# Softplus and du in turns of the decays' PSUM ring, and a new order of work on four engines

### What does this kernel compute?

```python
dt = softplus(einsum('blr,ir->bli', ts, dt_proj_w) + dt_proj_b)
A = -exp(A_log)
dA = exp(dt[..., None] * A)               # the decays
dBx = (dt * uT)[..., None] * Bm[:, :, None, :]
h = a2 * h + b2                           # scan over l with dA, dBx
y = einsum('blin,bln->bli', h, Cm) + D * uT
...
weights = softmax(x @ router_w.T)         # 8 experts, the best 2 are kept
```

### Which lines change?

Softplus and du are made in PSUM: each quarter of the channels takes a turn of its own in the ring of two decay banks, ahead of steps 0, 6, 22 and 36, so that the ring has 68 turns per group. ScalarE writes `1 + e` into the bank, VectorE makes the four steps there, and ScalarE copies the finished step sizes from PSUM to `delta` in SBUF. The logarithm goes to a tile of its own. The router's logits are shifted and exponentiated in PSUM, one small copy becomes a reduce, and the gates' last step uses a scalar operand. The calls stand in a new order on GpSimd, ScalarE, TensorE and VectorE; of that the diff below shows ScalarE's Softplus, Silu and logarithm calls among the decays, and VectorE's Softplus steps.

```diff
+    SOFT_AT = (0, 6, 22, 36)
...
-        tmp = sb("tmp", [P, 4 * NT])
+        lnv = sb("lnv", [P, 4 * NT])
...
+        ring_of = []
+        for s0 in range(SG):
+            ring_of += [("soft", q) for q in range(NQ) if SOFT_AT[q] == s0] + [("step", s0)]
+
+        def bank(kind, n):
+
+            return ring_of.index((kind, n)) % DAR
+
+        def bank_before(kind, n):
+
+            k = ring_of.index((kind, n)) - DAR
+            return ring_of[k][0], ring_of[k][1], k < 0
...
+            def bank_free(g, kind, n):
+
+                k, m, old = bank_before(kind, n)
+                at = g - 1 if old else g
+                if k == "soft":
+                    reached(act, dt_done, at * NQ + m + 1)
+                    return True
+                if m in DVE_C:
+                    reached(act, hcd_done, at * NDC + dvc(m + 1))
+                    return True
+                reached(act, h_done, H0 + at * SG + m + 1)
+                return False
...
-                if (s - DAR) % SG in DVE_C:
-
-                    reached(act, hcd_done, g * NDC + dvc(s - DAR + 1) if s >= DAR else (g - 1) * NDC + dvc(s - DAR + SG + 1))
-                    nc.scalar.copy(ps[:, s % DAR, :].rearrange("p (k t) -> p k t", t=T)[:, :, 0:1],
+                if bank_free(g, "step", s):
+                    nc.scalar.copy(ps[:, bank("step", s), :].rearrange("p (k t) -> p k t", t=T)[:, :, 0:1],
...
-                act.wait_ge(h_done, g * SG + s + 1)
...
-            def soft_one(g, h):
-
+            def soft_one(g, q):
+
+                act.wait_ge(sp_exp, g * 2 + q // 2 + 1)
+                bank_free(g, "soft", q)
+                nc.scalar.activation(ps[:, bank("soft", q), :], soft[:, (q % 2) * 2 * NT:(q % 2 + 1) * 2 * NT],
+                                     ACT.Identity, bias=1.0).then_inc(sp_one, 1)
+
+            def soft_back(g, q):
+                act.wait_ge(du_done, g * NQ + q + 1)
+                nc.scalar.copy(delta[:, 2 * q:2 * q + 2, :].rearrange("p a t -> p (a t)"), ps[:, bank("soft", q), :]).then_inc(dt_done, 1)
+
+            def soft_ln(g, h):
                 pp = g * 2 + h
                 act.wait_ge(sp_exp, pp + 1)
-                reached(act, sp_d, pp * 2)
-                nc.scalar.activation(tmp[:], soft[:], ACT.Identity, bias=1.0).then_inc(sp_one, 1)
-
-            def soft_ln(g, h):
-                pp = g * 2 + h
-                act.wait_ge(sp_c, pp * 2 + 2)
-                nc.scalar.activation(soft[:], soft[:], ACT.Ln, bias=1.0).then_inc(sp_ln, 1)
+                reached(act, sp_e, pp * 2)
+                nc.scalar.activation(lnv[:], soft[:], ACT.Ln, bias=1.0).then_inc(sp_ln, 1)
...
-                nc.scalar.activation(small[:, 24:24 + GB * NE], small[:, 24:24 + GB * NE], ACT.Exp).then_inc(lexp_done, 1)
+                nc.scalar.activation(ps[:, PS_ATT + 3, 0:GB * NE], ps[:, PS_ATT + 3, 0:GB * NE], ACT.Exp).then_inc(lexp_done, 1)
...
+                    soft_exp(g, 1)
+                    decays(g, 20)
                     soft_ln(g, 1)
-                    decays(g, 19)
...
+                    y_back(g, 0)
+                    soft_one(g, 2)
+                    gate_silu(g, 1)
                     decays(g, 21)
...
+                    decays(g, 22)
+                    soft_back(g, 2)
+                    decays(g, 23)
...
                 if nxt:
                     u_silu(j, 0)
                     tap3(j, 2)
-                if cur:
-                    gate_silu(g, 1)
-                if nxt:
                     u_silu(j, 1)
...
+                    gate_silu(j, 0)
+                    u_silu(j, 2)
+                if cur:
+                    decays(g, 45)
...
+                    decays(g, 50)
+                if nxt:
+                    u_silu(j, 3)
...
-                if nxt:
-                    u_silu(j, 2)
-                    gate_silu(j, 0)
-                    u_silu(j, 3)
...
+                acc = ps[:, bank("soft", q), :]
                 if s == 1:
 
-                    dve.wait_ge(sp_one, pp + 1)
-                    nc.vector.scalar_tensor_tensor(tmp[:, at], tmp[:, at], 1.0, soft[:, at], ALU.subtract, ALU.subtract).then_inc(sp_c, 1)
+                    dve.wait_ge(sp_one, pq + 1)
+                    nc.vector.scalar_tensor_tensor(acc, acc, 1.0, soft[:, at], ALU.subtract, ALU.subtract).then_inc(sp_c, 1)
...
-                    nc.vector.scalar_tensor_tensor(z, z, 0.0, tmp[:, at], ALU.max, ALU.subtract).then_inc(sp_d, 1)
+                    nc.vector.scalar_tensor_tensor(acc, z, 0.0, acc, ALU.max, ALU.subtract).then_inc(sp_d, 1)
...
-                    nc.vector.tensor_tensor(z, z, soft[:, at], ALU.add).then_inc(dt_done, 1)
+                    nc.vector.tensor_tensor(acc, acc, lnv[:, at], ALU.add).then_inc(sp_e, 1)
...
-                    nc.vector.tensor_tensor(du[:, q % 2, :], z, u[:, 2 * q:2 * q + 2, :].rearrange("p a t -> p (a t)"),
+                    nc.vector.tensor_tensor(du[:, q % 2, :], acc, u[:, 2 * q:2 * q + 2, :].rearrange("p a t -> p (a t)"),
...
-                nc.vector.tensor_copy(two[:, :, 0:2], top[:, :, 0:2]).then_inc(small_done, 1)
+                nc.vector.tensor_reduce(two[:, :, 0:2], top[:, :, 0:2].rearrange("p b (e o) -> p b e o", o=1),
+                                        AX.X, ALU.max).then_inc(small_done, 1)
...
-                    last = nc.vector.tensor_tensor(g_rep[:, b], wide(wt[:, b, 0:NE]), wide(left[:, b, 0:NE]), ALU.subtract)
+                    last = nc.vector.scalar_tensor_tensor(g_rep[:, b], wide(ex[:, b, :]), rtot[:, b:b + 1], wide(left[:, b, 0:NE]),
+                                                          ALU.mult, ALU.subtract)
...
+                    scan(g, 5)
+                    soft_step(1, g, 1)
+                    soft_step(2, g, 1)
+                    soft_step(3, g, 1)
                     soft_step(4, g, 1)
```

More of the change, by code:

```diff
@@ L376, in iteration @@
                 if cur:
+                    times_b(g, 20)
+                    times_c(g, 16)
+                    times_b(g, 21)
+                    times_c(g, 18)
+                    times_b(g, 22)
+                    times_c(g, 19)
+                    times_b(g, 23)
+                    times_c(g, 21)
+                    times_b(g, 24)
+                    times_b(g, 25)
+                    times_b(g, 26)
+                    times_c(g, 22)
                     times_b(g, 27)
                     times_b(g, 28)
-                    times_c(g, 24)
                     times_b(g, 29)
                     times_b(g, 30)
+                    times_c(g, 24)
+                    times_b(g, 31)
+                    times_b(g, 32)
+                    times_b(g, 33)
                     times_c(g, 26)
                     times_c(g, 27)
-                    times_b(g, 31)
                     times_c(g, 29)
-                    times_b(g, 32)
+                    times_b(g, 34)
                     times_c(g, 30)
-                    times_b(g, 33)
-                    times_b(g, 34)
                     times_b(g, 35)
-                    times_c(g, 32)
                     times_b(g, 36)
                     times_b(g, 37)
+                    times_c(g, 32)
+                    times_c(g, 34)
+                    times_c(g, 35)
                     times_b(g, 38)
-                    times_c(g, 34)
                     times_b(g, 39)
-                    times_c(g, 35)
+                    times_b(g, 40)
+                    times_b(g, 41)
                     times_c(g, 37)
                     times_c(g, 38)
-                    times_b(g, 40)
-                    times_b(g, 41)
                     times_b(g, 42)
+                    times_c(g, 40)
                     times_b(g, 43)
@@ L658, in iteration @@
                 if cur:
-                    decays(g, 4)
-                    gate_raw(g, 3)
-                    decays(g, 5)
+                    decays(g, 2)
+                    step_size(g, 3)
+                    decays(g, 3)
                 if p2:
@@ L664, in iteration @@
                 if cur:
-                    decays(g, 6)
+                    decays(g, 4)
+                if p2:
+                    experts_norm(g - 2, 1)
+                if cur:
+                    decays(g, 5)
                 if nxt:
                     total(j, 1)
+                if cur:
+                    soft_one(g, 1)
+                    gate_raw(g, 3)
+                if p2:
+                    experts_x(g - 2, 0)
+                if cur:
+                    decays(g, 6)
                 if p1:
                     y_back(g - 1, 7)
-                if cur:
-                    decays(g, 7)
                 if p2:
-                    experts_norm(g - 2, 1)
+                    experts_x(g - 2, 1)
                 if nxt:
@@ L676, in iteration @@
                 if cur:
-                    decays(g, 8)
-                    decays(g, 9)
-                    soft_one(g, 1)
+                    soft_back(g, 1)
+                    decays(g, 7)
```

(254 more changed lines are left out.)

388 lines of the change are left out of this document (151 added, 237 removed).

### Where does the old version spend its time?

The page is one execution under the profiler, slowest core; times in us unless marked ns, Lnnn a source line. Parts: engine busy times, 40 slices in busy tenths (PEclk is TensorE's granted clock), DMA queues, the critical chain, the costliest instruction groups (busy, mean ns, idle before and its releaser), DMA issues.

```text
span 5138.5 us, 143326 instructions
## 1 busy us (share of the span) xinstructions
PE 4659.6 (91%) x52548; PEld 3356.2 (65%) x52548; DVE 4631.4 (90%) x6051; ACT 4216.9 (82%) x8962; POOL 4395.1 (86%) x3467
## 2 busy tenths in 40 slices
PE   4799999999999999999999999999999999999986
PEld 3566666666666766666666666666666666666653
DVE  3899999999999999999999999999999999999962
ACT  3788888888888888888888888888888888888862
POOL 2988998988898988999988998898889898889870
PEclk8899999999999999999999999999999999999986
DMA  3212222212222211222221222221222221222200
GB/s 120 77 41 71 69 76 79 80 47 69 74 75 76 80 62 54 75 73 76 79 80 37 79 69 80 79 80 40 77 69 75 80 80 49 67 73 72 67 10 11
DMA packets 119316, 350.46 MB, mean 68 GB/s; under 512 B 18688, under 2 KB 19456, under 8 KB 118528
## 3 DMA queue, kind: packets, MB, share of 16 engines
q1 hardware_dynamic: 118656, 341.51, 20.2%
HBM read 323.64 MB, written 17.83 MB: 66 GB/s over the span
## 4 chain that ended last, share of the span: by engine, by line
PE 44%; issue 16%; POOL 16%; DVE 12%; ACT 11%; POOLq 0%; DVEq 0%; ACTq 0%; DMA 0%
POOL ring L306 10%; PE ps L1162 8%; PE ps L1114 6%; POOL ring L315 5%; PE ps L1182 5%; PE ps L1058 4%; PE ps L1069 3%; PE ps L1030 3%; DVE nmax L1520 3%; DVE ring L1498 3%; ACT ps L474 2%; PE ps L1005 2%; ACT probs_mem L628 2%; DVE hc L1601 2%; PE ps L1094 2%
## 5 line engine op out<-in xcount | busy, mean ns | idle before, releaser
L306 POOL TENSOR_TENSOR ring<-du,bc 128x512 f32<-128x512 f32 x2048 | 2640.6, 1309 | 374.6 <-PE ps L1114 276.8
L315 POOL TENSOR_TENSOR ring<-ring,bc 128x512 f32<-128x512 f32 x1280 | 1715.4, 1350 | 185.6 <-DVE ring L1498 180.2
L474 ACT ACTIVATE ps<-delta,a_neg 128x254 f32<-128x254 f32 x4096 | 1767.6, 469 | 114.7 <-DVE ring L1498 103.5
L1498 DVE TENSOR_TENSOR_SCAN ring<-ps,ring 128x512 f32<-128x512 f32 x1280 | 1536.2, 1211 | 45.6 <-ACT ps L474 30.8
L1114 PE MATMUL ps<-ident,ring 128*128 128x128 f32 x8192 | 1090.0, 279 | 45.1 <-POOL ring L315 39.7
L1114 PEld LDWEIGHTS ps<-ident,ring 128*128 128x128 f32 x8192 | 932.4, 143 | 243.8 <-issue 172.3
L1498 DVE TENSOR_TENSOR_SCAN ps<-ps,ring 128x512 f32<-128x512 f32 x768 | 935.2, 1218 | 123.6 <-ACT ps L474 119.0
L1482 DVE TENSOR_TENSOR ring<-ps,bc 128x512 f32<-128x512 f32 x768 | 526.4, 685 | 12.4
L1182 PE MATMUL ps<-w_in,xt_a 128*128 128x256 f32 x2048 | 484.6, 391 | 37.7 <-ACT yz L562 20.1
L628 ACT ACTIVATE probs_mem<-ps 128x768 f32<-128x768 f32 (+1 forms) x512 | 441.8, 908 | 52.6 <-PE ps L1058 50.1
L1162 PE MATMUL ps<-xt_a,w_in 128*128 128x256 f32 x2048 | 476.8, 386 | 7.4 <-DVE hc L1601 4.1
(11 more groups left out here) (139 smaller groups left out, 6550.3 us busy)
## 6 DMA issues: line engine op xcount, KB each, us to landing
w_in<-in_w_in SPq DMA_DIRECT2D x256, 512.0 KB, 3.6
bc<-bc_rows SPq DMA_DIRECT2D x256, 512.0 KB, 5.9
x_new<-in_x SPq DMA_DIRECT2D x32, 512.0 KB, 6.1
x_res<-in_x SPq DMA_DIRECT2D x32, 512.0 KB, 5.0
enc<-in_ctx SPq DMA_DIRECT2D x64, 256.0 KB, 3.8
out<-x_att SPq DMA_DIRECT2D x32, 512.0 KB, 3.0
w_outp<-in_w_outp SPq DMA_DIRECT2D x1, 2048.0 KB, 8.2
bc_rows<-bc_sb SPq DMA_DIRECT2D x128, 8.0 KB, 1.4
```

The source lines that it names most:

```text
L306: nc.gpsimd.tensor_tensor(ring[:, s % RING, :].rearrange("p (n t) -> p n t", n=2), du[:, q % 2, (ic % 2) * NT:(ic % 2 + 1) * NT].rearrange ...
L315: nc.gpsimd.tensor_tensor(ring[:, s % RING, :], ring[:, s % RING, :], bc[:, s % RS, 2:4, :].rearrange("p a t -> p (a t)"), ALU.mult).then_ ...
L474: nc.scalar.activation(ps[:, s % DAR, (n % 2) * NT:(n % 2 + 1) * NT].rearrange("p (b t) -> p b t", b=GB)[:, :, 1:T], delta[:, ic, :].rearr ...
L1498: nc.vector.tensor_tensor_scan(state, ps[:, s % DAR, :], ring[:, s % RING, :], 0.0, ALU.mult, ALU.add).then_inc(h_done, 1)
```

### What were the times without the change?

| | |
|---|---|
| time, median of 3 (lowest to highest) | 5135.03 us (5134.79 to 5142.79) |
| profiled execution: its time, span | 5140.37 us, 5138.5 us |
| TensorE busy | 4659.6 us, 91% |
| VectorE busy | 4631.4 us, 90% |
| GpSimd busy | 4395.1 us, 86% |
| ScalarE busy | 4216.9 us, 82% |
| chain that ended last | PE 44%, issue 16%, POOL 16%, DVE 12%, ACT 11% |
| scans on VectorE (1280 and 768) | 1211 and 1218 ns each |
| decays on ScalarE (4096) | 469 ns each |
| GpSimd products with B, with C | 2048 of 1309 ns, 1280 of 1350 ns |

### What happened to the run time?

Run time went down by 3.1%.

The changed kernel takes 4975.34 us (median of 4, 4972.81 to 4981.51) against 5136.0 us for the kernel before, run again beside it: a ratio of 0.9686, 95% interval 0.967 to 0.9703, 161 us less.

The account below looks back on a forecast made before the run. VectorE and TensorE were taken to bound the kernel together. Of 192 us saved on VectorE about two thirds, 125 us, were to reach the end, with ScalarE's 198 us mostly hidden: 5010 us, range 4925 to 5120.

Parts of the forecast that it names:

- Price of the steps: VectorE's four Softplus steps: with a PSUM operand each costs 685 ns, giving back 192 us of VectorE.
- The router "adds a little": VectorE's router steps: their move to PSUM adds a little gain, which was given no price.
- the sum: Whole kernel: of 192 us saved on VectorE about two thirds reach the end, -125 us, giving 5010 us.
- ScalarE's price: ScalarE: 128 copies back, 75 us, and 96 more table loads, 123 us; 198 us in all, mostly hidden.
- Two thirds of VectorE's saving reach the end: Whole kernel: about two thirds of VectorE's 192 us shorten the time, -125 us; TensorE and ScalarE take the rest.
- work taken from an engine with little idle time shows in the end: VectorE, about 160 us idle per 3000: work taken from it should show in the time until TensorE stops it.
- TensorE, which the forecast had take part of the rest: TensorE in the steady stretch: its own 94% busy share, with the fuller ScalarE, takes the unseen part of 192 us.
- The way to the other side: Decay banks: VectorE stands 2.1 us in each of 128 turns, 270 us lost, about 5213 us; slower given 0.13.

### Why was the prediction right, and which terms were off?

The forecast was 5010 us with a range of 4925 to 5120, faster; the changed kernel took 4975. The main cause of the gain is that VectorE's Softplus, du and router steps no longer read all of their operands from SBUF, where they waited for GpSimd's products. With Softplus and du alone put back on SBUF operands, in the changed order, the kernel took 5229.74 us, 254 more; with the router alone put back 5064.83, 89 more. The two add up to more than the gain of 161 us, as steps with SBUF operands last longer in the changed order than before; how the 161 us split is not shown.

- Price of the steps: right. The forecast took the 685 ns of a product of the same shape that reads PSUM, and so 192 us for the four steps of Softplus and du; they now take 684 to 693 ns and gave back 190 us. The reason is in the spread of a single step: the first of the four took 683/1038/1770 ns (shortest, median, longest) before and takes 671/682/700 now. In the kernel before, each of its 123 executions of over 750 ns began inside a product of GpSimd and ended 0.55 us after that product's end. The Trainium skill, page "SBUF — State Buffer", section "SBUF: two separate sides", has VectorE and GpSimd contend for a shared port pair when a VectorE operation has two SBUF inputs and GpSimd reads SBUF, the later one being fully blocked until the other's instruction ends. The trace agrees for these steps. It also shows a longer wait: with the router in SBUF, in the changed order, a product of 128 x 16 numbers lasted 3.28 us, through three GpSimd products in a row, until GpSimd paused.
- The router "adds a little": the term that was mis-sized. It was left out of the sum. Its three steps were small in the groups (532, 719 and 809 ns, some 80 us in all), but they stand in front of TensorE's turning (transposing) of the gates. In the old order the router alone in PSUM made the kernel 63 us faster: VectorE's busy time fell by 50 us, and TensorE's wait for the gates from 48.4 to 2.9 us. The sum fell 36 us short of the measured 161; a router term of 63 us is more than that, so the rest of the sum was not exact either. One of the three steps is not a matter of two operands: the copy of 128 x 4 numbers has one, in SBUF, and took 809 ns, ending with the GpSimd product in which it began; as a reduction of the same numbers, still in SBUF, it takes 158.
- ScalarE's price: right in its parts. 13 table loads a group for 10 were counted, 96 more; there are 93 more, at 1283 ns, and the 128 copies take 74.6 us. ScalarE's busy time rose by 184 us and its share of the steady stretch from 86% to 93%. What this costs in the end was not measured by itself.
- Two thirds of VectorE's saving reach the end: too simple. In the changed order added VectorE work came through almost whole: du made three times over took 158 us more for 166 us of VectorE. In the old order it did not: without one Softplus step 29 us for 71, without two 20 us for 188, and without two and with the router in PSUM 122 us for 270. So the reasoning that work taken from an engine with little idle time shows in the end held for the changed order only. TensorE, which the forecast had take part of the rest, rose from 93.6% to 95.1% of the steady stretch.
- The way to the other side, that each turn makes VectorE stand for 2.1 us because it holds one of two banks, did not come. VectorE's wait for ScalarE's first write of a turn is 28.3 us in all, 19.2 of them once, at the first turn; its wait for decays is 163 us in the changed kernel against 150 before.
- What the new order does, which the forecast gave no price: with the old Softplus operands and the router in PSUM it is 1.8% slower than the kernel before, and 157 us slower than the old order with the same router (5229.74 against 5072.6; the former also has ScalarE's extra work). The four steps take 632.6 us in it against 542.4, so, as run, the order paid only with Softplus' operands in PSUM. But the old order with the router in PSUM and two Softplus steps left out, which relieves VectorE by more than the change does and has none of ScalarE's extra work, stayed at 5013 us, 38 above. How much of these 38 us belongs to which engine's order was not separated. Softplus as it is in the change was not run in the old order, where the steps of one quarter are spread over up to 32 scans and would hold a bank as long.

### What carries over to other kernels?

Where VectorE and GpSimd work side by side, look at the shortest and the longest time of one instruction, not at its mean: here the same shape took 0.68 and 1.77 us, busy time hid waiting, and one operand in PSUM took it away. Look also for small instructions in front of an engine that works in a fixed order: three small router steps were worth 63 us where they freed 50 us of VectorE, and TensorE's wait behind them fell by 45.5. And an idle share near zero does not say what an engine's saved time is worth: 188 us taken off VectorE gave 20 us in one order, while 166 us added cost 158 in another.

### What did the runs show of the hardware?

A VectorE step with two SBUF operands can last until the GpSimd product in which it begins has ended: so did the 123 long ones of the 128 first steps of Softplus in the kernel before. It can also wait through several. With the router back in SBUF in the changed order, a product of 128 x 16 numbers took 175 ns at the shortest, 3.1 us as the median and 3.5 at the longest; in the kernel before the same product took 719 ns on average and in 30 of 32 groups ended with the GpSimd product in which it began, though GpSimd went on without a gap. What makes the difference is not shown. Taking work away elsewhere can bring the longer wait about: without two Softplus steps in the old order this product went from 719 to 2605 ns. With one operand in PSUM it took 174 to 176 ns in all 32 groups.
